# Router scores and the compression product as rounded halves, with the first centring, two K mix chunks and two gatings moved between steps

**Profiler page.** One profiled execution on the slowest core, in us unless ns is written; L12 is line 12 of the kernel. 1 busy time (PEld: TensorE's weight loads), 2 busy tenths in 40 slices (PEclk: granted clock), 3 DMA queues, 4 the chain that ended last, 5 costly groups with the idle time before them and its releaser, 6 DMA issues.

```text
span 2700.8 us, 37073 instructions
## 1 busy us (share of the span) xinstructions
PE 2561.0 (95%) x12356; PEld 2033.2 (75%) x12356; DVE 2221.8 (82%) x4125; ACT 1823.5 (68%) x3735; POOL 666.6 (25%) x496
## 2 busy tenths in 40 slices
PE   5799999999999999999999999999999999999974
PEld 4577877777877777877777777777787777787753
DVE  6678888889888889888889888889888888888864
ACT  6467766677766676766676766676766667776554
POOL 2102322212322221322221322221332221232221
PEclk9899999999999999999999999999999999999986
DMA  7334434444434444534444444444444444443310
GB/s 278 125 125 156 156 125 148 141 137 153 162 121 155 141 141 141 172 123 150 136 139 145 167 135 147 140 134 148 156 148 133 141 141 141 156 156 110 125 63 31
DMA packets 93649, 380.77 MB, mean 141 GB/s; under 512 B 7058, under 2 KB 7698, under 8 KB 60948
## 3 DMA queue, kind: packets, MB, share of 16 engines
q1 hardware_dynamic: 93460, 378.41, 41.2%
HBM read 336.44 MB, written 41.94 MB: 140 GB/s over the span
## 4 chain that ended last, share of the span: by engine, by line
PE 64%; DVE 23%; issue 6%; ACT 5%; POOL 1%; DMA 0%; DVEq 0%; SPq 0%; ACTq 0%; POOLq 0%
PE proj_ps L935 14%; PE proj_ps L937 12%; PE proj_ps L936 12%; DVE mix_lo L1208 4%; PE turn_ps L895 3%; DVE raw_mix L1201 3%; PE head_ps L958 2%; PE head_ps L1094 2%; PE head_ps L1095 2%; PE head_ps L1096 2%; DVE tg L1248 2%; PE turn_ps L1095 2%; PE turn_ps L1096 2%; PE turn_ps L1094 2%; ACT mix_hi L586 2%
## 5 line engine op out<-in xcount | busy, mean ns | idle before, releaser
L935 PE MATMUL proj_ps<-mix_hi,w_slot 128*128 128x512 f32 x2048 | 858.8, 419 | 23.4 <-POOL mix_lo L480 10.3
L937 PE MATMUL proj_ps<-mix_hi,w_slot 128*128 128x512 f32 x2048 | 810.6, 396 | 0.0
L936 PE MATMUL proj_ps<-mix_lo,w_slot 128*128 128x512 f32 x2048 | 809.8, 395 | 0.0
L487 POOL TENSOR_TENSOR head_rs<-head_ve,mhalf 128x64 f32<-128x64 f32 x32 | 337.6, 10549 | 940.3 <-DVE head_ve L1252 940.3
L935 PEld LDWEIGHTS proj_ps<-mix_hi,w_slot 128*128 128x128 f32 x2048 | 386.9, 189 | 113.7 <-DVE va L1234 20.7
L937 PEld LDWEIGHTS proj_ps<-mix_hi,w_slot 128*128 128x128 f32 x2048 | 385.0, 188 | 93.4
L936 PEld LDWEIGHTS proj_ps<-mix_lo,w_slot 128*128 128x128 f32 x2048 | 387.1, 189 | 81.6 <-issue 7.9
L1201 DVE SCALAR_TENSOR_TENSOR raw_mix<-dx,vec,xnT 128x512 f32<-128x512 f32 x512 | 354.7, 750 | 3.4 <-POOL mix_lo L480 2.3
L586 ACT ACTIVATE mix_hi<-raw_mix 128x1024 fp32r<-128x1024 f32 x256 | 266.5, 1056 | 89.8 <-DVE raw_mix L1201 85.8
L1208 DVE TENSOR_TENSOR mix_lo<-raw_mix,mix_hi 128x1024 fp32r<-128x1024 f32 x252 | 297.2, 1220 | 29.8 <-ACT mix_hi L586 28.8
L462 POOL TENSOR_TENSOR rs_e<-ve_e,mhalf 128x2 f32<-128x2 f32 x64 | 65.1, 1018 | 628.0 <-ACT ve_e L569 628.0
(11 more groups left out here) (184 smaller groups left out, 5058.2 us busy)
## 6 DMA issues: line engine op xcount, KB each, us to landing
w_slot<-w_stream SPq DMA_DIRECT2D x250, 1024.0 KB, 5.0
xa<-x SPq DMA_DIRECT2D x32, 1024.0 KB, 5.5
x<-x SPq DMA_DIRECT2D x32, 1024.0 KB, 5.5
out<-x SPq DMA_DIRECT2D x32, 1024.0 KB, 8.6
w_stream<-w_slot SPq DMA_DIRECT2D x2, 2048.0 KB, 9.9
w_plain<-w_proj SPq DMA_DIRECT2D x3, 1024.0 KB, 7.3
w_stream<-o_hi SPq DMA_DIRECT2D x2, 1024.0 KB, 4.5
w_stream<-o_lo SPq DMA_DIRECT2D x2, 1024.0 KB, 5.2
```

Of the source, the lines that this page charges most:

```text
L487: pool.tensor_tensor(head_rs[:].rearrange("p g h -> p (g h)"), head_ve[:], mhalf[:], ALU.pow).then_inc(head_rs_done, 1)
L935: pe.matmul(proj_ps[m][:], weight[:, m, 0, cols], hi, start=(c == 0), stop=False)
L936: pe.matmul(proj_ps[m][:], weight[:, m, 0, cols], lo, start=False, stop=False)
L937: last = pe.matmul(proj_ps[m][:], weight[:, m, 1, cols], hi, start=False, stop=(c == C - 1))
```

**Timings so far.**

| | before |
|---|---|
| median of 3 runs | 2702.34 us (2701.25 to 2702.55) |
| the profiled execution's own time | 2702.57 us |
| its span in the profile | 2700.8 us |
| PE busy | 2561.0 us (95%) |
| PE weight load busy | 2033.2 us (75%) |
| DVE busy | 2221.8 us (82%) |
| ACT busy | 1823.5 us (68%) |
| POOL busy | 666.6 us (25%) |
| chain that ended last | PE 64%, DVE 23%, issue 6%, ACT 5%, POOL 1% |
| granted TensorE clock, mean | 0.981 |

**Task.**

```python
# attention: four projections of mixed rows, a decayed sum, a norm within each head of 32
v, k, r, g = [(m*x + (1-m)*roll(x, 1)) @ W.T + b  for m, W, b in ...]
rw  = r * (decayed_sum(k*v) + u*k*v)
ln  = (rw - mean_head(rw)) * rsqrt(var_head(rw) + eps)
x   = x + layernorm((sigmoid(g) * ln) @ Wo.T + bo)
# feed-forward: xf = layernorm(x), 512 wide
cluster = argmax(calibrate(xf @ cluster_sigs.T))            # 8 columns
tile    = argmax(calibrate(xf @ sigs.T)[:, cluster])        # 64 columns; entries of sigs and cluster_sigs are -1, 0 or 1
comp    = tanh(gelu(xf @ compress_w1 + b1) @ compress_w2 + b2)   # 512 -> 128 -> 2
mag     = relu(comp @ w1[tile] + b1[tile]) @ w2[tile] + b2[tile]
x       = x + layernorm(layernorm(xf + mag * directions[tile] * scale))
```

**Patch.**

- `sigT` becomes fp32r (its entries are exact in it), `w1T` becomes `w1_hi` and `w1_lo`. The transposed rows are split as well: ScalarE's copy out of PSUM writes the high half `xf_hi`, and VectorE subtracts it from PSUM to give `xf_lo` (`low_rows`, new). They lie where `o_lo` and `o_hi` lie.
- Scores are computed the other way round, signatures stationary and rows moving, in two halves of 256 rows (`scores_half`, new) into a projection bank; VectorE scales them into `acc` (`scaled_scores`, new) and TensorE turns them back (`turn_scores`, new). The compression product goes into another projection bank. ScalarE reads the cluster scores for its Exp out of PSUM.
- Centring of chunks 0 and 1 of the step that is just projected stands between the two halves, at the step's end, and their gating and squares follow there, the gating now ahead of the squares. Chunks 2 and 3 are centred where they were and gated after the routing chain.
- K's mix: chunks 0 and 1 stay at the end of the step before, chunks 2 and 3 and both low parts come after the routing chain.
- The third and fourth `directed` of a step are no longer back to back.

```diff
@@ tensor engine
             def center_chunk(s, m):
                 pe.wait_ge(rw_done, C * s.n + m + 1)
-                if m == 0 and s.least >= 1:
-                    pe.wait_ge(xfT_done, G * s.n - G + 1)
-                if m == 1 and s.least >= 1:
-                    pe.wait_ge(sc_done, s.n)
+                if m < 2 and s.least >= 1:
+                    pe.wait_ge(xf_low, G * s.n - G + m + 1)
                 if m >= 2:
+                    pe.wait_ge(sq_done, C * s.n + m - 1)
                     pe.wait_ge(cg_done, C * s.n + m - 1)
                 pe.matmul(head_ps[m % 2][:], center, va[:, m, :], start=True, stop=True).then_inc(centered, 1)
+            def scores_half(s, f, i):
+                toks = slice(2 * i * P, 2 * i * P + 2 * P)
+                pe.wait_ge(xf_low, G * f.n + 2 * i + 2)
+                if i == 0:
+                    pe.wait_ge(tg_done, C * s.n + 3)
+                for c in range(C):
+                    pe.matmul(score_ps[0:COLS, toks], sigT[:, c, :], xf_hi[:, c, toks], start=(c == 0), stop=False)
+                    last = pe.matmul(score_ps[0:COLS, toks], sigT[:, c, :], xf_lo[:, c, toks],
+                                     start=False, stop=(c == C - 1))
+                if i == 1:
+                    last.then_inc(scoresT_ps, 1)
+                for c in range(C):
+                    pe.matmul(hidden_bank[:, toks], w1_hi[:, c, :], xf_hi[:, c, toks], start=(c == 0), stop=False)
+                    pe.matmul(hidden_bank[:, toks], w1_hi[:, c, :], xf_lo[:, c, toks], start=False, stop=False)
+                    last = pe.matmul(hidden_bank[:, toks], w1_lo[:, c, :], xf_hi[:, c, toks],
+                                     start=False, stop=(c == C - 1))
+                if i == 1:
+                    last.then_inc(hidden_ps, 1)
+            def turn_scores(f):
+                pe.wait_ge(scoresT_done, f.n + 1)
+                for g in range(G):
+                    last = pe.transpose(score_ps[:, g * COLS:g * COLS + COLS], acc[0:COLS, 0, g * P:g * P + P],
+                                        ident[0:COLS, 0:COLS])
+                last.then_inc(scores_ps, 1)
@@ body, tensor engine
-                if do_norm:
-                    center_chunk(h, 0)
-                    center_chunk(h, 1)
                 if do_proj:
                     project(s, V, 0)
...
                     turn_rows(h, (2, 3))
-                    for g in range(G):
-                        pe.wait_ge(xfT_done, G * h.n + max(g + 1, 2))
-                        for c in range(C):
-                            last = pe.matmul(head_ps[1][:, g * COLS:g * COLS + COLS], xfT[:, c, g * P:g * P + P],
-                                             sigT[:, c, :], start=(c == 0), stop=(c == C - 1))
-                    last.then_inc(scores_ps, 1)
-                    for c in range(C):
-                        last = pe.matmul(turn_ps[0][:], w1T[:, c, :], xfT[:, c, :], start=(c == 0), stop=(c == C - 1))
-                    last.then_inc(hidden_ps, 1)
+                    scores_half(s if do_proj else h, h, 0)
+                if do_proj:
+                    center_chunk(s, 0)
+                    center_chunk(s, 1)
+                if do_norm:
+                    scores_half(s if do_proj else h, h, 1)
+                    turn_scores(h)
@@ vector engine
             def gate_centered(s, m):
-                dve.wait_ge(sq_done, C * s.n + m + 1)
+                if m < 2:
+                    dve.wait_ge(centered, C * s.n + m + 1)
+                else:
+                    dve.wait_ge(sq_done, C * s.n + m + 1)
...
+            def low_rows(s, p):
+                for g in (2 * p, 2 * p + 1):
+                    toks = slice(g * P, g * P + P)
+                    dve.wait_ge(xfT_done, G * s.n + g + 1)
+                    dve.tensor_tensor(xf_lo[:, :, toks], row_ps[g][:].rearrange("p (c t) -> p c t", c=C),
+                                      xf_hi[:, :, toks].bitcast(F32), ALU.subtract).then_inc(xf_low, 1)
+            def scaled_scores(f):
+                dve.wait_ge(scoresT_ps, f.n + 1)
+                dve.tensor_scalar(acc[0:COLS, 0, :], score_ps[0:COLS, :], neg_it[0:COLS, 2:3], EXP_MAX,
+                                  ALU.mult, ALU.min).then_inc(scoresT_done, 1)
@@ body, vector engine
                     tile_scores(e)
-                if do_norm:
-                    gate_centered(h, 0)
-                    gate_centered(h, 1)
-                if do_proj and s.least >= 1:
-                    low_part(s, K, 0)
-                    low_part(s, K, 1)
                 for k in range(CURVE_LINKS):
-                    if do_norm and k in (5, 9):
-                        gate_centered(h, {5: 2, 9: 3}[k])
                     if do_end:
                         curve_link(e, 1, k)
                 if do_end:
                     chosen(e)
                 if do_proj:
+                    if s.least >= 1:
+                        mix_chunk(s, K, 2)
+                        mix_chunk(s, K, 3)
+                if do_norm:
+                    head_variance(h)
+                if do_proj:
+                    if s.least >= 1:
+                        low_part(s, K, 0)
+                        low_part(s, K, 1)
+                if do_norm:
+                    gate_centered(h, 2)
+                    gate_centered(h, 3)
+                if do_proj:
                     for c in range(C):
                         mix_chunk(s, R, c)
-                if do_norm:
-                    head_variance(h)
...
                 if do_mix:
                     delta(a)
-                    for c in range(C):
-                        mix_chunk(a, V, c)
+                    mix_chunk(a, V, 0)
+                    mix_chunk(a, V, 1)
+                if do_norm:
+                    low_rows(h, 0)
+                if do_mix:
+                    mix_chunk(a, V, 2)
+                    mix_chunk(a, V, 3)
+                if do_norm:
+                    low_rows(h, 1)
+                if do_mix:
                     low_part(a, V, 0)
                     low_part(a, V, 1)
-                    for c in range(C):
-                        mix_chunk(a, K, c)
+                    mix_chunk(a, K, 0)
+                    mix_chunk(a, K, 1)
+                if do_norm:
+                    scaled_scores(h)
+                if do_proj:
+                    gate_centered(s, 0)
+                    gate_centered(s, 1)
                 if do_norm:
-                    scores(h)
                     for k in range(CURVE_LINKS):
+                        if k == 4:
+                            scores(h)
                         curve_link(h, 0, k)
@@ body, scalar engine
-                if do_norm:
-                    square_heads(h, 0)
-                    square_heads(h, 1)
...
                     values(s, 2)
+                    if s.least >= 1:
+                        high_part(s, K, 1)
...
                     high_part(a, K, 0)
-                    high_part(a, K, 1)
                 if do_norm:
-                    act.wait_ge(sc_done, h.n + 1)
-                    act.activation(ex[0][:], sc[:, :, TILES:COLS], ACT.Exp).then_inc(ex_done, 1)
+                    act.wait_ge(scores_ps, h.n + 1)
+                    act.activation(ex[0][:], score_ps[:, 0:G * COLS].rearrange("p (g e) -> p g e", g=G)[:, :, TILES:COLS],
+                                   ACT.Exp).then_inc(ex_done, 1)
+                if do_proj:
+                    square_heads(s, 0)
+                    square_heads(s, 1)
```

More of the change, by code:

```diff
@@ L62 @@
 GATE_LINKS = CLUSTER_LINKS + CURVE_LINKS + G
-READY = 13 + C
+READY = 14 + C
 TURNED = G + 2
@@ L126, in build @@
         SLOT = {V: 0, R: 0, K: 1, OUT: 1, GATE: 2}
-        sigT = sb("sigT", [P, C, COLS])
-        w1T = sb("w1T", [P, C, HID])
+        sigT = sb("sigT", [P, C, COLS], F32R)
+        w1_hi = sb("w1_hi", [P, C, HID], F32R)
+        w1_lo = sb("w1_lo", [P, C, HID], F32R)
         w2 = sb("w2", [P, 2])
@@ L174, in build @@
         xfT, o_lo = shared("xfT", "o_lo", [P, C, T])
+        xf_hi, xf_lo = o_lo, o_hi
         head_ve = sb("head_ve", [P, G * H])
@@ L196, in build @@
         sc = sb("sc", [P, G, COLS])
-        hS = sb("hS", [P, T])
+        hS, ohT = shared("hS", "ohT", [P, T])
         ex = [sb(f"ex{i}", [P, G, CLUSTERS]) for i in range(2)]
@@ L213, in build @@
         onehot = sb("onehot", [P, G, 2, TILES])
-        ohT = sb("ohT", [P, T], F32R)
         comp = sb("comp", [P, G, 2])
@@ L226, in build @@
         q_neg = x1[1][:, :, 2 * TILES:3 * TILES]
+        w1_in = x1[1][:, :, 3 * TILES:3 * TILES + HID]
+        sig_in = x1[1][:, :, D - COLS:D]
         spreader_in = x1[0][:, 0, :]
@@ L235, in build @@
         row_ps = [head_ps[0], head_ps[1], turn_ps[0], turn_ps[1]]
+        score_ps, hidden_bank = proj_ps[1], proj_ps[2]
         early_in = sem("early_in")
@@ L304, in build @@
         xfT_done = sem("xfT_done")
+        xf_low = sem("xf_low")
+        scoresT_ps = sem("scoresT_ps")
```

(68 more changed lines are left out.)

2 lines of the change are left out of this document (removed).

**Estimate beforehand.** TensorE was taken to set the pace in the steady steps, unless VectorE then does. Per step 1.5 + 1.2 - 0.7 = 2.0 us saved, times 31 or 32 steps 62 us, so 2640 us; predicted 2642 us, range 2610 to 2682.

**Outcome.** The kernel now needs 4.4% less time.

The changed kernel takes 2585.07 us (median of 4 runs, 2584.37 to 2585.41) against 2702.45 us before (4 runs): a ratio of 0.9564, 95% interval 0.9552 to 0.9576, 117.4 us less. The time forecast was 2642 us with a range of 2610 to 2682 us; the kernel is faster than the whole range.

A forecast was written before the change was run, and what follows sets the result against it.

The forecast's parts named there:

- 0.7 us a step for VectorE: Last 10 us of a step: VectorE's work nearly as long as TensorE's, K's low parts and gatings late; 0.7 us off.
- 0.4 us for joints between the formats: Between fp32 and fp32r work, and at the half waiting for its low rows: 0.4 us of the 1.9 us given back.
- The format of the products: Scores and compression product: 7.4 us a step in fp32 becomes 5.5 us in fp32r with transposes, saving 1.9 us.
- the 0.12 us a product: Estimate for one fp32r matmul of 256 columns, 0.12 to 0.13 us; 40 of them, 5.0 us a step.
- The third centring's wait: TensorE's third centring waits for VectorE's gating, 1.2 us a step; should go with first gatings before the V products.
- The forecast's route to a slower kernel: VectorE's added 3.2 us between last residual and turn-back, 0.4 us on K's low parts: 0.9 us a step, 2731 us; slower 0.08.

**Why the prediction was right in its direction and wrong in its size.**

The forecast was 2642 us (2610 to 2682), the measured time 2585 us. The sign and the mechanism held: TensorE's sequence set the pace, and what left it left the time. What failed were two amounts taken off the gain without a row behind them, 0.7 us a step for VectorE and 0.4 us for joints between the formats; neither appeared. A third gain, 0.37 us, was not seen. The sum was 2.0 us a step, the measured shortening is 3.87 us a step (80.51 to 76.64 us). The main cause of the outcome is that TensorE's step lost 2.6 us of work, most of it by the format of the products, and its 1.3 us of idle time (79.22 us busy in a step of 80.51 us before, 76.64 in 76.64 us after; TensorE has 95% of the chain that ended last against 64%), while VectorE's added work stayed just off its path.

**The format of the products: 1.9 us was nearly right, the 0.4 us given back failed.** The prediction took 7.4 us of fp32 work against 5.5 us of fp32r work, saving 1.9 us, and gave back 0.4 us for the joints between the formats and for the half that waits for its low rows, so 1.5 us. Measured from start to start, and without the centring that stands among them, these products took 7.05 us before and 5.00 us after, 2.05 us less. The 7.4 us were two shown durations that overlap their neighbours, 0.35 us too much. On the other side 40 products took 4.7 us and not 5.0, and the four transposes 0.22 us and not 0.5, so the errors nearly cancel, which is luck. (One of the figures behind the 0.12 us a product was misread: the old score matmuls are 16 and not 32, each has two records, so one took 0.22 us and not 0.117. The other figure, half of 0.23 us, carries the estimate.) Of the 0.4 us nothing appeared. The first fp32r product behind an fp32 centring is shown 0.40 us early and its successor is that much later, so the centring fills 1.72 us and no more, and the second half finds its low rows ready. With the products put back to fp32 in their new places (without the low halves) the kernel took 2656.9 us, 2.3 us more a step, so none of TensorE's saved time was hidden elsewhere.

**The third centring's wait: right.** This matmul had to wait until VectorE had gated the first chunk and freed its bank. It was priced by the idle time, 37.3 us in 31 steps, 1.2 us a step. The stretch from the first V product to that centring fell from 4.51 to 2.88 us, but 0.40 us of the 4.51 belong to the first centrings, so the wait and the V products shrank by 1.23 us. The wait itself was 1.32 us: 1.16 us of idle time and 0.16 us by which the last product's shown length (0.39 us) goes beyond its pace (0.23 us). The other 0.09 us are lost again behind the turn-back, where the first V product holds the next off for 0.32 us.

**The 0.7 us a step taken off for VectorE: this step failed, and it is the largest.** No row stood behind it. It was reasoned that VectorE's work in the last 10 us is nearly as long as TensorE's, and then a cost was charged although "nearly as long" is not longer. In the kernel after, VectorE ends its scaling of the scores 0.47 us before TensorE starts to turn them back, and TensorE waits there for nothing. The near miss was real: with two mix chunks (1.33 us) put back in front of the scaling the kernel took 2615.4 us, 1.0 us a step more. So the fear named the right place; the split of K's mix was the part of the change that answered it. The prediction counted the two chunks that stayed and did not ask what moving the other two away left as room.

**0.37 us a step that were not seen.** The first GATE product waited for VectorE's use of the first R product, and the change put that use three operations earlier on VectorE. In the kernel before, this alone took the time from 2703.1 to 2688.5 us. The waits of TensorE's weight loads had it (20.7 us in 31 times) and were not read; the matmul's own list did not show it in full.

**The parts do not simply add.** 0.55 us of format (0.4 of it given back for nothing), 0.03 us of wait, 0.7 us of wrongly charged VectorE, 0.37 us unseen and small rests of 0.22 us make up the 1.87 us a step that were missing. But with the first centrings and their gating put back to the start of the next step, and all else as after, the kernel took 2768.3 us, and 2846.4 us with the gating ahead of the squares there: both slower than before the change. VectorE then gates behind the routing chain, as in the kernel before, but comes there later against TensorE; TensorE waits 2.9 to 3.5 us a step, another 1.1 us at the turn-back, and the granted clock falls at the gap. So the new scores with the first centrings in their old place are a loss; the whole old order with the new scores was not run. The forecast's route to a slower kernel (VectorE's added work all on the path, 0.9 us a step) was of the right kind for that order. While the clock held, these steps were 0.6 and 1.1 us longer than before; what the route lacked is the fall of the clock, to which some 46 and 106 us more are put down. How large the gain of the centring's move would be with the old scores in their old bank was not run; with fp32 products in the new places the kernel took 46 us less than before (2656.9 against 2703.0 us), which is the nearest measure.

**What to carry to other kernels.**

Where one engine sets the pace, write its step as a row of stretches between the starts of landmark instructions, before and after: the differences add up to the result, and shown durations of overlapped matmuls do not. Lay no border right behind a plain fp32 matmul that an fp32r one follows: its start is shown 0.40 us early here, and moving such a border made a gain of 2.05 us look like 1.65 us. Take nothing off a forecast without a row that shows the cost. Work added to the second engine is free or dear by where it stands: ask at each handover how long before the other's need it ends, and charge only what is over. Look at the weight loads' waits too, and fill the gap in which one engine converts something for the other (here the centring between two halves) instead of shortening it.

**What the runs showed of the hardware.**

A gap of 3.4 us in TensorE's work each step cost more than the gap. In the kernel with the first centrings put back and gated ahead of the squares, the granted clock was 0.78 in the 13 us around such a gap and 0.56 in the 13 us behind it, with TensorE fully busy; the mean of the run was 0.938, and of the 261 us lost 155 us are 31 steps of 5.0 us more, which is what a step loses while the clock holds, and the other 106 us are put down to the clock. With the squares first the gap was 2.9 us and the clock fell less in all (0.965); some 46 us are put down to it. In the kernel before, whose wait at this place was 1.2 us, it stood at 1.00 over the steady steps (1000 to 2500 us). The Trainium skill, TensorE: Matmul & The Clock Gate, section What's actually happening, says that the array's clock is gated to one of two rates by how busy it has been, and that the full one has to be held by activity; these traces agree, with 0.50 and 1.00 in the stretches that lie within one level.

The fall came in some steps and not in others though the gap was nearly the same each time: with 3.41 to 3.44 us in the steady steps, nearly every second step had it (81.64 us, then 89.0 us). What decides it was not tried.

A change from plain fp32 to fp32r on TensorE cost nothing here. Two fp32 matmuls of 512 columns fill 1.72 us whether an fp32 matmul follows or an fp32r one; in the second case only the start of the next record is shown early.
